# Storing half the channels of a residual stream one column later, in an eight-core Trainium2 kernel

## The chip, the cores and the metric

The kernel runs on all eight cores of one Trainium2 chip. Each core works alone on one of four batches (two cores per batch hold the same local layers), and nothing is exchanged between cores in the part that concerns us. Times are device microseconds of the slowest core; smaller is better. Engines are named TensorE (PE), VectorE (DVE), ScalarE (ACT), GpSimd (POOL) and SyncE (SP), which here issues the loads.

## The reference, cut to what matters

The network has eight stages on x of 4 x 512 x 128: cross attention, experts, a pointer attention, the local layers, and four more. The local layers are six pairs of an attention over windows of 32 tokens with 16 heads of 64, and a gated feed-forward of 341 channels with a LayerNorm. Each of both halves of a layer reads its input through a token shift: channels 0 to 63 of the token itself, channels 64 to 127 of the token before it.

```python
def shift_tokens(t):
    a, s = jnp.split(t, 2, -1)
    s = jnp.pad(s, ((0, 0), (1, 0), (0, 0)))[:, :-1]
    return jnp.concatenate([a, s], -1)
...
for i in range(DEPTH):
    x = attn_layer(shift_tokens(x), Wqkv[i], q_scale[i], k_scale[i], Wo[i]) + x
    x = ffn_layer(shift_tokens(x), ln_g[i], ln_b[i], W1[i], b1[i], W2[i], b2[i]) + x
```

## The kernel before

All matrices are kept with channels on the 128 partitions and the 512 tokens along the columns. In the local layers the tokens are cut into two halves of 256 (TS). One half of one layer is a stream; there are 12 of them, stream i being layer i // 2 and half b = i % 2. A stream has two units, one for each group g of eight heads (u = 2i + g). The residual is the tile Y of 513 columns: column 0 is zero, token t is column t + 1.

A unit goes through these steps, each named by a letter and a number. P0 to P3 project q and k of two blocks of 128 tokens (L812, 128x512 into banks 4 and 5), P4 and P5 project v, P6 to P9 transpose the finished q and k (L821). In between ScalarE squares each projection (L905), VectorE multiplies it with two rotary tables (L995) and sums the squares (L998, L1001, L1003), GpSimd adds the rotated halves (L1057), ScalarE takes the root (R, L898), and GpSimd scales (K, L1064). ScalarE evicts v (L909) and the transposes (L919). Attention of two heads n = 0 to 3 is S (scores, L759 and L766; VectorE L933, L937), X (exp, ScalarE L863), E (sum and reciprocal, VectorE L940, L942), the scaling by GpSimd (also X in its list, L1045), T (transposes L776, evicted by ScalarE L868), C (values, L793, two heads pairs at once), D (eviction, L873).

F0 to F7 are the rest of a stream: F0 the output projection (L832) and its sum into Y (L1010), F1 to F3 a LayerNorm (L117, L122, L129 on TensorE; L135 and L136 on ScalarE; L140 and L150 on VectorE; L145 on GpSimd; L885), F4 to F6 the three blocks of the gated layer (L848, L849; L889; L1022), F7 the second matrix (L853) and its sum into Y (L1026).

The shift is made by copies. `l1f_shift` writes the 256 shifted tokens into a tile of their own, L_SH ahead of P0 (step N of VectorE's list) and L_SF within F0: 64 partitions straight (L965), 64 partitions from one column earlier (L968, or L970 and L971 for b = 1). Since the other half of the tokens can already have been updated, the last column of half 0 is kept in BND (L967) and half 1 takes it from there. Step N for b = 0 also makes the four rotary tables of the next layer (`l1f_tables`, L958), ahead of the shift.

The order is written out by hand. ORDER holds for each engine one list that runs once per stream i; a step "3P0" is step P0 of unit 2i + 3, "2F4" on TensorE and ScalarE is F4 of stream i (VectorE's list before the change has the same digits; a list may be turned round the loop by one stream, so that its digits are two lower). Semaphores of each kind of step carry the dependences, and every engine goes through its list in order. SyncE's list, from line 1676 on, moves the values of each unit, and loads the next layer's weights when the last use of the old ones is counted.

## Time and profile before

| | us |
|---|---|
| median of 3 runs | 911.2 (907.64 to 914.27) |
| profiled execution | 909.69 |
| span of its slowest core, core 6 | 907.8 |
| spans of the others | 899.4 to 904.2 |
| TensorE busy in core 6 | 800.2 (88%) |
| VectorE, ScalarE, GpSimd busy | 593.6, 497.4, 377.0 |
| mean granted clock of TensorE, core 6 | 0.974 |

The span runs from the first to the last instruction of a core. Busy time is the union of an engine's instructions; TensorE's weight loads run beside its products. The idle time in square brackets of a timeline row is what lay ahead of that row on its engine, with what ended it. "issue" as releaser means that no instruction seen in the profile ended exactly there. A row with x4 merges several instructions, and a projection counts two.

### The profile page before, as it was taken

What the parts mean: (1) busy time and instruction counts of PE and PEld (TensorE: products, weight loads), DVE (VectorE), ACT (ScalarE), POOL (GpSimd) and SP (SyncE); (2) the same over time, 40 slices, a digit from 0 to 9 for tenths busy, and PEclk for the clock granted to TensorE, in tenths of its full rate; (3) what the DMA queues carried; (4) which work ended last, traced back from release to release, by engine and by line L of the source; (5) the groups of instructions that cost most, each with busy time, mean ns of one, the idle gap of its engine ahead of it and who ended that gap; (6) DMA issues with size and microseconds to landing.
All of it is one profiled execution on the core that took longest, in us unless ns stands there. A gap on an engine that the chain in (4) does not pass through costs nothing.

```text
span 907.8 us, 18191 instructions; the slowest of 8 cores (899.4 to 907.8 us)
## 1 busy us (share of the span) xinstructions
PE 800.2 (88%) x7099; PEld 504.0 (56%) x7108; DVE 593.6 (65%) x1196; ACT 497.4 (55%) x894; POOL 377.0 (42%) x468
## 2 busy tenths in 40 slices
PE   6889897689798989888998989798977899988998
PEld 5254365256465656555655656465665644653487
DVE  3428755587878888888878787878732444347544
ACT  2225212477677777767776777677733352125542
POOL 3005302675656565747565666656512400000000
PEclk9989899899999999999999999999969999999999
DMA  7400000022104111311211122102203200400000
GB/s 205 149 1 0 1 1 0 24 69 67 25 25 106 53 25 48 83 53 25 77 54 54 48 64 81 39 26 65 59 2 118 88 1 0 185 1 1 1 1 7
DMA packets 21265, 43.85 MB, mean 48 GB/s; under 512 B 7773, under 2 KB 11068, under 8 KB 20284
## 3 DMA queue, kind: packets, MB, share of 16 engines
q1 hardware_dynamic: 21180, 42.69, 15.9%
q8 instruction: 57, 0.93, 0.4%
q14 instruction: 28, 0.23, 0.1%
HBM read 31.54 MB, written 0.13 MB: 35 GB/s over the span
## 4 chain that ended last, share of the span: by engine, by line
PE 56%; DVE 23%; ACT 11%; issue 8%; POOL 1%; DMA 0%; ACTq 0%; another core or an unknown queue 0%; DVEq 0%; SPq 0%; POOLq 0%
PE PS L812 8%; DVE ARENA L995 5%; PE PS L832 5%; PE PS L1271 5%; PE PS L1266 5%; PE PS L161 5%; ACT ARENA L919 4%; DVE ARENA L998 4%; PE PS L793 3%; PE PS L848 2%; PE PS L117 2%; PE PS L424 2%; PE PS L849 2%; PE PS L282 2%; PE PS L776 2%
## 5 line engine op out<-in xcount | busy, mean ns | idle before, releaser
L812 PE MATMUL PS<-WQKV,ARENA 128*128 128x512 f32 x288 | 153.4, 635 | 28.6 <-issue 14.8
L1057 POOL TENSOR_TENSOR ARENA<-ARENA 128x256 f32<-128x256 f32 x192 | 135.4, 726 | 63.0 <-DVE ARENA L995 63.0
L145 POOL TENSOR_TENSOR LN_R<-LN_S,NHALF 128x2 f32<-128x2 f32 (+1 forms) x32 | 21.3, 676 | 318.2 <-DVE LN_S L140 318.1
L995 DVE TENSOR_TENSOR ARENA<-PS,ARENA 128x1024 f32<-128x1024 f32 x96 | 116.9, 1217 | 21.2 <-ACT ARENA L905 20.3
L1045 POOL TENSOR_TENSOR ARENA<-ARENA 128x384 f32<-128x384 f32 x96 | 80.1, 839 | 99.2 <-DVE ARENA L942 99.1
L1064 POOL TENSOR_TENSOR ARENA<-ARENA 128x512 f32<-128x512 f32 x96 | 98.0, 1043 | 3.6 <-ACT ARENA L898 1.7
L905 ACT ACTIVATE ARENA<-PS 128x512 f32<-128x512 f32 x96 | 57.2, 596 | 60.7 <-PE PS L812 60.7
L812 PEld LDWEIGHTS PS<-WQKV,ARENA 128*128 128x128 f32 x288 | 48.7, 193 | 69.9 <-issue 34.4
L821 PE MATMUL PS<-IDF,ARENA 128*128 128x128 f32 x384 | 62.6, 286 | 19.0 <-POOL ARENA L1064 18.6
L933 DVE TENSOR_REDUCE ARENA<-PS 128x4 f32<-128x384 f32 x96 | 51.5, 537 | 25.3 <-PE PS L766 24.7
L868 ACT ACTIVATE ARENA<-PS 128x512 f32<-128x512 f32 x96 | 56.9, 592 | 18.1 <-PE PS L776 17.2
L135 ACT ACTIVATE LN_Q<-PS 128x256 f32<-128x256 f32 (+1 forms) x32 | 11.9, 372 | 98.8 <-PE PS L117 98.7
L998 DVE TENSOR_REDUCE ARENA<-ARENA 128x8 f32<-128x512 f32 x96 | 64.8, 675 | 0.0
L821 PEld LDWEIGHTS PS<-IDF,ARENA 128*128 128x128 f32 x384 | 41.4, 141 | 39.1 <-POOL ARENA L1064 29.3
L937 DVE TENSOR_TENSOR ARENA<-PS,ARENA 128x384 f32<-128x384 f32 x96 | 53.6, 558 | 10.1 <-DVE ARENA L933 0.5
L940 DVE TENSOR_REDUCE ARENA<-ARENA 128x4 f32<-128x384 f32 x96 | 52.5, 547 | 9.0 <-ACT ARENA L863 8.7
L793 PE MATMUL PS<-ARENA,MOEW 128*64 128x64 f32 x1536 | 57.0, 229 | 0.8 <-ACT ARENA L868 0.8
L793 PEld LDWEIGHTS PS<-ARENA,MOEW 128*64 128x64 f32 x1536 | 50.2, 142 | 12.5 <-ACT ARENA L868 9.6
L161 PE MATMUL PS<-LN_W 128*128 128x128 f32 x418 | 56.6, 287 | 0.0
L919 ACT ACTIVATE ARENA<-PS 128x512 f32<-128x512 f32 x96 | 53.7, 588 | 2.6 <-PE PS L821 2.6
L863 ACT ACTIVATE ARENA<-ARENA 128x384 f32<-128x384 f32 x96 | 50.1, 522 | 9.1 <-DVE ARENA L937 8.2
L161 PEld LDWEIGHTS PS<-LN_W 128*128 128x128 f32 x418 | 53.1, 201 | 2.1 <-issue 1.2
(337 smaller groups left out, 1526.6 us busy)
## 6 DMA issues: line engine op xcount, KB each, us to landing
WQKV<-L1F_qkv SPq DMA_DIRECT2D x12, 768.0 KB, 4.6
MOEW<-MOEW SPq DMA_DIRECT2D x36, 256.0 KB, 3.4
MOEW<-L2F_w SPq DMA_DIRECT2D x2, 2048.0 KB, 11.5
MOEW<-L3F_w SPq DMA_DIRECT2D x2, 2048.0 KB, 12.0
...
```

The costliest lines, as they stand in the source:

```text
L161: pe.matmul(PS[:, bank, 0:P], CENTER, CENTER, start=True, stop=True)
L793: mm = pe.matmul(PS[half(v), PV_BANK + n, j * TS + t * P + r * QS:j * TS + t * P + (r + 1) * QS], values, L_PK[2 * n + j][:, r, v, t, :], ...
L812: pe.matmul(PS[:, proj_bank(p), :], L_SH[:, t * P:(t + 1) * P], W_QKV[:, g, q, :], start=True, stop=True).then_inc(p_proj, 1)
L821: mm = pe.transpose(PS[:, proj_bank(j), h * P:(h + 1) * P], L_QK[j][:, h * P:(h + 1) * P], IDF[:, :])
L868: act.activation(L_PK[n].rearrange("p r v t n -> p r (v t n)"), PS[:, PT_BANK:PT_BANK + 2, 0:2 * NTS * QS], ACT.Copy).then_inc(p_pte, 1)
L905: act.activation(L_SQ[p % 2], PS[:, proj_bank(p), :], ACT.Square).then_inc(p_sq, 1)
L919: act.activation(dst[:, 4 * g:4 * g + 4, t0:t0 + P], src, ACT.Copy).then_inc(p_tev, 1)
L995: dve.tensor_tensor(L_T12[p % 2].rearrange("p k (h d) -> p k h d", h=8), raw, both, ALU.mult).then_inc(p_t12, 1)
L998: dve.tensor_reduce(L_SS[:, 8 * p:8 * p + 8], L_SQ[p % 2].rearrange("p (h d) -> p h d", h=8), AX, ALU.add).then_inc(p_ss, 1)
L1045: pool.tensor_tensor(seen(n), seen(n), by_query(L_RS[n]), ALU.mult).then_inc(p_nrm, 1)
L1057: ins = pool.tensor_tensor(qk[:, :, v, :], t1[:, :, v, :], t2[:, :, 1 - v, :], ALU.add)
L1064: pool.tensor_tensor(qk, qk, along(L_RN[:, 8 * p:8 * p + 8], DH), ALU.mult).then_inc(p_qk, 1)
```

## The change

Y becomes two blocks of 257 columns, one for each half of the tokens. In block b, channels 0 to 63 of token t stand in column t and channels 64 to 127 in column t + 1. The slice of the first 256 columns (`tokens(b)`) is then the shifted input itself; TensorE reads it for the projections and for the LayerNorm. `l1f_shift`, L_SH, L_SF and their semaphores go. In exchange every instruction that writes or sums Y is cut into two, one for 64 partitions each (`channels(b)`): the LayerNorm's output at the start, F0, F7, and the final sum into X. The first column of the upper channels of block 1 must be the last of block 0 (`before(1)`, `last(0)`). Before each update of b = 1 a copy puts there the value kept in BND, and after each update of b = 0 VectorE waits for its own sum and copies the last column to BND.

P0 now waits for the F7 of the same half one layer earlier (p_y), where it waited for the copies. Step N is left with the tables alone, and F1 waits for the sum of F0. The lists of all four engines are set anew. In the terms of the old digits: 2S0 goes ahead of 3P0, 2T1 behind the next 4P1; VectorE's tables 4N stand between 2F2 and 2F3 (as 2N between 0F2 and 0F3 in its list, which is turned round by one stream), its 1E steps no longer stand inside its four P; GpSimd has 2F2 ahead of 3K0; ScalarE has 3X1 and 3X2 ahead of 4P6 and two T steps, 2T1 and 2T2, in a row, as has TensorE.

```diff
--- before.py
+++ after.py
@@ -654,7 +654,7 @@
         QSPAN = QS + WIN
         TS, NTS = T // NS, NT // NS
         UNITS = DEPTH * NS * 2
-        Y = sb("Y", [P, T + 1])
+        Y = sb("Y", [P, NS * (TS + 1)])
         BND = sb("BND", [P, 2])
         WQKV = sb("WQKV", [P, 2 * 3 * T])
         W_QKV = WQKV[:, :].rearrange("p (g s n) -> p g s n", g=2, s=3)
@@ -675,7 +675,6 @@
                           for k in range(2)]
         l1_const, w_qkv, w_ff, w_qks = sem("l1_const"), [sem("w_qkv0"), sem("w_qkv1")], sem("w_off"), sem("w_qks")
         c = carver()
-        L_SH = c(TS)
         L_TAB = c(4 * NT * DH).rearrange("p (i t d) -> p i t d", i=4, t=NT)
         L_QT = c(NPAIR * T).rearrange("p (h n) -> p h n", h=NPAIR)
         L_KT = c(NPAIR * (WIN + T)).rearrange("p (h n) -> p h n", h=NPAIR)
@@ -687,13 +686,13 @@
         L_SQ = [c(T), c(T)]
         L_T12 = [c(2 * T).rearrange("p (k n) -> p k n", k=2) for _ in range(2)]
         L_QK = [c(T) for _ in range(2 * NTS)]
-        L_SF, L_XC, L_XG = c(TS), c(TS), c(TS)
+        L_XC, L_XG = c(TS), c(TS)
         L_H = [c(TS) for _ in range(3)]
-        (p_sh, p_proj, p_sq, p_t12, p_add, p_ss, p_rc, p_rn, p_qk, p_turn, p_tev, p_v, p_s, p_max,
-         p_exp, p_inv, p_nrm, p_pt, p_pte, p_pv, p_cx, p_out, p_y, p_sf, p_xg, p_ga, p_gelu, p_h, p_tab, p_pre) = [
+        (p_proj, p_sq, p_t12, p_add, p_ss, p_rc, p_rn, p_qk, p_turn, p_tev, p_v, p_s, p_max,
+         p_exp, p_inv, p_nrm, p_pt, p_pte, p_pv, p_cx, p_out, p_y, p_xg, p_ga, p_gelu, p_h, p_tab, p_pre) = [
             sem("p_" + n) for n in (
-                "sh proj sq t12 add ss rc rn qk turn tev v s max "
-                "exp inv nrm pt pte pv cx out y sf xg ga gelu h tab pre").split()]
+                "proj sq t12 add ss rc rn qk turn tev v s max "
+                "exp inv nrm pt pte pv cx out y xg ga gelu h tab pre").split()]
         p_early = [sem("p_early0"), sem("p_early1")]
         S_BANK, PT_BANK, PROJ, PV_BANK = 0, 2, 4, 6
         NJ, NV = 2 * NTS, NTS
@@ -704,13 +703,13 @@
 
 
         ORDER = {
-            "pe": "1S0 2P0 2P1 0T2 0C0 0T3 2P2 2P3 1S1 0C1 2P4 2P5 2P6 1S2 2P7 1T0 2P8 1S3 2P9 1T1 3P0 3P1 1T2 1C0 1T3 "
-                  "3P2 1C1 3P3 2F0 3P4 2S0 2F1 3P5 2F2 2S1 3P6 2F3 2S2 3P7 2F4 2F5 2T0 2F6 2S3 3P8 2F7 3P9 2T1",
-            "act": "0X0 1P5 0X1 0F3 0F4 1P6 0F5 0T0 0F6 1P7 0X2 1P8 1P9 0X3 0T1 2P0 0T2 1X0 2P1 0T3 2P2 2P3 0D0 2R 2P4 "
-                  "2P5 1X1 2P6 2P7 1X2 1T0 2P8 2P9 1X3 1T1 0D1 3P0 1T2 3P1 1T3 1D0 3P2 1D1 3P3 3R 3P4 2F1",
-            "dve": "1E0 2P1 2P2 2P3 1S1 1S2 1E1 1E2 1S3 1E3 3P0 3P1 3P2 3P3 2F0 2S0 2F2 2S1 2F3 2E0 2S2 2F4 2F5 2E1 2F6 "
-                  "2S3 2F7 2E2 4N 2E3 3S0 4P0",
-            "pool": "2K2 2K3 1X1 1X2 1X3 3P0 3P1 3P2 3P3 3K0 2F2 3K1 3K2 2X0 3K3 2X1 2X2 2X3 4P0 3X0 4P1 4P2 4P3 4K0 4K1",
+            "pe": "2P9 1T1 2S0 3P0 3P1 1T2 1C0 1T3 3P2 1C1 3P3 2F0 2S1 2F1 3P4 2F2 3P5 2F3 2S2 3P6 2F4 3P7 2F5 2F6 2S3 "
+                  "3P8 3P9 2F7 2T0 3S0 4P0 4P1 2T1 2T2 4P2 4P3 3S1 2T3 2C0 2C1 4P4 4P5 3S2 4P6 4P7 3S3 3T0 4P8",
+            "act": "1X3 1T1 3P0 0D1 1T2 3P1 1T3 3P2 1D0 1D1 3P3 3R 2X0 2F1 3P4 3P5 2X1 2F3 2F4 3P6 3P7 2F5 2F6 2X2 3P8 "
+                  "3P9 2X3 2T0 4P0 4P1 2T1 2T2 4P2 4P3 2T3 3X0 4R 4P4 2D0 4P5 3X1 3X2 4P6 4P7 3T0 4P8 4P9",
+            "dve": "1P0 1P1 1P2 1P3 0F0 0S1 0F2 2N 0F3 0S2 0F4 0E0 0E1 0F5 0F6 0S3 0E2 0F7 0E3 1S0 2P0 2P1 2P2 2P3 1S1 "
+                  "1E0 1S2 1E1 1E2 1S3 1E3 2S0",
+            "pool": "3P0 3P1 3P2 3P3 2F2 3K0 3K1 3K2 3K3 2X0 2X1 2X2 4P0 2X3 4P1 4P2 4P3 4K0 4K1 3X0 4K2 4K3 3X1 3X2 3X3",
         }
 
         def through_units(engine, attend, project, feed):
@@ -741,12 +740,27 @@
         def half(h):
             return slice(DH * (h % 2), DH * (h % 2) + DH)
 
+        def tokens(b):
+
+
+            return Y[:, b * (TS + 1):b * (TS + 1) + TS]
+
+        def channels(b):
+            at = b * (TS + 1)
+            return (slice(0, 64), Y[0:64, at:at + TS]), (slice(64, P), Y[64:P, at + 1:at + 1 + TS])
+
+        def before(b):
+            return Y[64:P, b * (TS + 1):b * (TS + 1) + 1]
+
+        def last(b):
+            return Y[64:P, b * (TS + 1) + TS:(b + 1) * (TS + 1)]
+
         def sub(r, size):
             return slice(r * size, (r + 1) * size)
 
         def l1f_tensor(pe):
             ln2_tensor(pe, LN_L1F, X)
-            pe.wait_ge(p_pre, 4)
+            pe.wait_ge(p_pre, 5)
 
             def attend(u, what, n):
                 g, b = u % 2, stream(u)
@@ -803,13 +817,14 @@
             if p < NP:
                 if p == 0:
                     pe.wait_ge(w_qkv[g], 16 * (i // NS) + 16)
-                    pe.wait_ge(p_sh, i + 1)
+                    if i >= NS:
+                        pe.wait_ge(p_y, 2 * (i - NS) + 3)
                     if u > 0:
                         pe.wait_ge(p_tev, NJ * u)
                 elif p >= 2:
                     pe.wait_ge(p_t12, NJ * u + p - 1)
                 t, q = (p // 2, p % 2) if p < NJ else (p - NJ, 2)
-                pe.matmul(PS[:, proj_bank(p), :], L_SH[:, t * P:(t + 1) * P], W_QKV[:, g, q, :], start=True, stop=True).then_inc(p_proj, 1)
+                pe.matmul(PS[:, proj_bank(p), :], tokens(i % NS)[:, t * P:(t + 1) * P], W_QKV[:, g, q, :], start=True, stop=True).then_inc(p_proj, 1)
             j = p - NP
             if 0 <= j < NJ:
                 pe.wait_ge(p_qk, NJ * u + j + 1)
@@ -832,8 +847,8 @@
                     mm = pe.matmul(PS[:, 7, 0:TS], WO[:, h, :], L_CX[:, h, :], start=h == 0, stop=h == NPAIR - 1)
                 mm.then_inc(p_out, 1)
             elif s == 1:
-                pe.wait_ge(p_sf, i + 1)
-                ln_tensor_center(pe, LN_BLOCKS + i, L_SF, TS)
+                pe.wait_ge(p_y, 2 * i + 2)
+                ln_tensor_center(pe, LN_BLOCKS + i, tokens(i % NS), TS)
             elif s == 2:
                 ln_tensor_var(pe, LN_BLOCKS + i, TS)
             elif s == 3:
@@ -921,8 +936,16 @@
         def l1f_vector(dve):
             dve.wait_ge(l1_const, 16 * 2)
             l1f_tables(dve, 0)
-            ln2_vector(dve, LN_L1F, X, Y[:, 1:T + 1])
+            for i, at in halves(T):
+                ln_vector_rs(dve, LN_L1F + i, bank=1 + i, **at)
+            for i in range(NS):
+                dve.wait_ge(ln_bc, LN_L1F + i + 1)
+                dve.wait_ge(ln_kept, LN_L1F + i + 1)
+                for rows, y in channels(i):
+                    ins = dve.tensor_tensor(y, LN_C[rows, i * TS:(i + 1) * TS], PS[rows, 1 + i, 0:TS], ALU.mult)
+                ins.then_inc(ln_out, 1)
             dve.wait_ge(ln_out, LN_L1F + 2)
+            dve.tensor_copy(before(1), last(0)).then_inc(p_pre, 1)
             dve.wait_ge(p_y, 1)
             dve.wait_ge(p_pre, 4)
 
@@ -943,12 +966,15 @@
 
             through_units("dve", attend, lambda u, what, n: l1f_project_vector(dve, u, what, n), lambda i, n: l1f_ff_vector(dve, i, n))
             dve.wait_ge(p_y, 2 * DEPTH * NS + 1)
-            dve.tensor_tensor(X[:, :], X[:, :], Y[:, 1:T + 1], ALU.add).then_inc(x_done, 1)
+            for b in range(NS):
+                for rows, y in channels(b):
+                    ins = dve.tensor_tensor(X[rows, b * TS:(b + 1) * TS], X[rows, b * TS:(b + 1) * TS], y, ALU.add)
+            ins.then_inc(x_done, 1)
 
         def l1f_early_vector(dve):
 
             dve.wait_ge(l1_const, 16 * 2)
-            dve.memset(Y[:, 0:1], 0.0).then_inc(p_y, 1)
+            dve.memset(before(0), 0.0).then_inc(p_y, 1)
             dve.tensor_copy(BANDS[:, :], BANDS32[:, :]).then_inc(p_pre, 1)
 
         def l1f_tables(dve, l):
@@ -958,31 +984,12 @@
                 dve.tensor_tensor(L_TAB[:, k, :, :], ROPE[:, k, :, :], over(QKS[:, k, :], NT), ALU.mult).then_inc(p_tab, 1)
             dve.wait_ge(p_tab, 4 * l + 4)
 
-        def l1f_shift(dve, b, use, dst, done):
-
-
-            y0 = 1 + b * TS
-            dve.tensor_scalar(dst[0:64, :], Y[0:64, y0:y0 + TS], 1.0, None, ALU.mult)
-            if b == 0:
-                dve.tensor_copy(BND[64:P, use:use + 1], Y[64:P, TS:TS + 1])
-                dve.tensor_scalar(dst[64:P, :], Y[64:P, 0:TS], 1.0, None, ALU.mult).then_inc(done, 1)
-            else:
-                dve.tensor_copy(dst[64:P, 0:1], BND[64:P, use:use + 1])
-                dve.tensor_copy(dst[64:P, 1:TS], Y[64:P, y0:y0 + TS - 1]).then_inc(done, 1)
-
         def l1f_project_vector(dve, u, what, p):
             i, b = u // 2, stream(u)
             if what == "N":
-                if i >= 1:
-                    dve.wait_ge(p_proj, NP * u)
-                    dve.wait_ge(p_sh, i)
-                if i >= NS:
-                    dve.wait_ge(p_y, 2 * (i - NS) + 3)
-                if b == 0:
-                    if u > 0:
-                        dve.wait_ge(p_t12, NJ * u)
-                        l1f_tables(dve, i // NS)
-                l1f_shift(dve, b, 0, L_SH, p_sh)
+                if b == 0 and u > 0:
+                    dve.wait_ge(p_t12, NJ * u)
+                    l1f_tables(dve, i // NS)
                 return
             if p < NJ:
                 t, q = NTS * b + p // 2, p % 2
@@ -1004,14 +1011,16 @@
 
         def l1f_ff_vector(dve, i, s):
             l, b = i // NS, i % NS
-            y = Y[:, 1 + b * TS:1 + (b + 1) * TS]
             if s == 0:
                 dve.wait_ge(p_out, 2 * i + 1)
-                dve.tensor_tensor(y, y, PS[:, 7, 0:TS], ALU.add).then_inc(p_y, 1)
-                dve.wait_ge(p_y, 2 * i + 2)
-                if i:
-                    dve.wait_ge(p_sf, i)
-                l1f_shift(dve, b, 1, L_SF, p_sf)
+                if b:
+                    dve.tensor_copy(before(b), BND[64:P, 1:2])
+                for rows, y in channels(b):
+                    ins = dve.tensor_tensor(y, y, PS[rows, 7, 0:TS], ALU.add)
+                ins.then_inc(p_y, 1)
+                if b == 0:
+                    dve.wait_ge(p_y, 2 * i + 2)
+                    dve.tensor_copy(BND[64:P, 1:2], last(b))
             elif s == 2:
                 ln_vector_rs(dve, LN_BLOCKS + i, TS)
             elif s == 3:
@@ -1023,8 +1032,14 @@
                                          in1=L_H[m][0:mw, :], op0=ALU.add, op1=ALU.mult).then_inc(p_h, 1)
             else:
                 dve.wait_ge(p_out, 2 * i + 2)
-                dve.scalar_tensor_tensor(out=y, in0=PS[:, 6, 0:TS], scalar=B2[:, 0:1], in1=y,
-                                         op0=ALU.add, op1=ALU.add).then_inc(p_y, 1)
+                if b:
+                    dve.tensor_copy(before(b), BND[64:P, 0:1])
+                for rows, y in channels(b):
+                    ins = dve.scalar_tensor_tensor(out=y, in0=PS[rows, 6, 0:TS], scalar=B2[rows, 0:1], in1=y, op0=ALU.add, op1=ALU.add)
+                ins.then_inc(p_y, 1)
+                if b == 0:
+                    dve.wait_ge(p_y, 2 * i + 3)
+                    dve.tensor_copy(BND[64:P, 0:1], last(b))
 
         def l1f_pool(pool):
             pool.memset(L_KT[:, :, 0:WIN], 0.0).then_inc(p_pre, 1)
```

## Rows read from the trace of the kernel before

**Rows 1.** Busy time by engine in one layer: us, busy (instructions), clock, DMA

```profile
318.00:403.50 85.50, 76.40 (x904) 49.87 (x904) 69.64 (x135) 62.79 (x108) 53.39 (x66) 1.00 0.20 56
```

**Rows 2.** Waits of TensorE in one layer, 403.5 to 489: us, times, longest

```profile
PE PS L821 <- POOL ARENA L1064: 2.9, 2, 1.5
PE PS L812 <- issue: 2.9, 2, 2.3
```

**Rows 3.** Timeline of TensorE over one stream: start, us, line, [idle before, releaser]

```profile
318.76 1.96 PE L812 MATMUL PS<-WQKV,ARENA 128*128 128x512 f32 x4 [2.30 <-issue]
...
321.04 1.15 PE L793 MATMUL PS<-ARENA,MOEW 128*64 128x64 f32 x32
...
330.31 0.66 PE L821 MATMUL PS<-IDF,ARENA 128*128 128x128 f32 x4 [1.46 <-POOL ARENA L1064]
...
335.04 1.96 PE L812 MATMUL PS<-WQKV,ARENA 128*128 128x512 f32 x4
...
341.90 3.62 PE L832 MATMUL PS<-ARENA,WO 128*128 128x256 f32 x16
...
347.20 0.70 PE L117 MATMUL PS<-ARENA,LN_W 128*128 128x256 f32 x2 [0.28 <-DVE ARENA L971]
...
356.59 1.56 PE L853 MATMUL PS<-ARENA,W 128*128 128x256 f32 x6
...
360.51 1.95 PE L812 MATMUL PS<-WQKV,ARENA 128*128 128x512 f32 x4 [0.58 <-issue]
```

**Rows 4.** Timeline of VectorE in the same stream: start, us, line

```profile
315.91 2.06 DVE L958 TENSOR_TENSOR ARENA<-ROPE,QKS 128x256 f32<-128x256 f32 x4
318.01 0.28 DVE L965 TENSOR_SCALAR ARENA<-Y 64x256 f32<-64x256 f32 x1
318.31 0.15 DVE L967 COPY BND<-Y 64x1 f32<-64x1 f32 x1
318.38 0.28 DVE L968 TENSOR_SCALAR ARENA<-Y 64x256 f32<-64x256 f32 x1
...
328.46 0.35 DVE L1003 RECIPROCAL ARENA<-ARENA 128x32 f32<-128x32 f32 x1
...
346.01 0.76 DVE L965 TENSOR_SCALAR ARENA<-Y 64x256 f32<-64x256 f32 x1
...
346.86 0.28 DVE L971 COPY ARENA<-Y 64x255 f32<-64x255 f32 x1
```

**Rows 5.** Groups of VectorE by line and shape, whole span: busy us, mean ns

```profile
L1026 DVE SCALAR_TENSOR_TENSOR Y<-PS,B,Y 128x256 f32<-128x256 f32 x12 | 5.8, 485 | 7.5 <-PE PS L853 7.5
...
L1596 DVE TENSOR_TENSOR ARENA<-PS,ARENA 1x512 bf16<-1x512 f32 x8 | 5.4, 680 | 0.3
...
L1010 DVE TENSOR_TENSOR Y<-Y,PS 128x256 f32<-128x256 f32 x12 | 5.1, 424 | 16.9 <-PE PS L832 16.9
...
L946 DVE TENSOR_TENSOR X<-X,Y 128x512 f32<-128x512 f32 x1 | 0.7, 693 | 0.0
```

**Rows 6.** Chain of work that ended last, same stream: start, us, what

```profile
319.89 0.60 ACT ARENA L905
```

**Rows 7.** Timeline of ScalarE, next layer: table load and two copies

```profile
415.28 1.28 ACT L863 ACT_TABLE_LOAD   x1
...
417.01 1.07 ACT L919 ACTIVATE ARENA<-PS 128x512 f32<-128x512 f32 x2
```

**Rows 8.** Timeline of GpSimd, same layer: P, the four K, LayerNorm row

```profile
409.43 1.40 POOL L1057 TENSOR_TENSOR ARENA<-ARENA 128x256 f32<-128x256 f32 x2 [0.19 <-DVE ARENA L995]
...
414.44 4.04 POOL L1064 TENSOR_TENSOR ARENA<-ARENA 128x512 f32<-128x512 f32 x4
...
434.60 0.70 POOL L145 TENSOR_TENSOR LN_R<-LN_S,NHALF 128x2 f32<-128x2 f32 x1 [2.74 <-DVE LN_S L140]
```

**Rows 9.** Timeline of TensorE at the first layer boundary

```profile
231.92 3.65 PE L812 MATMUL PS<-WQKV,ARENA 128*128 128x512 f32 x4 [2.30 <-issue]
```

**Rows 10.** Timeline of TensorE in the drain of the last stream

```profile
667.75 1.97 PE L793 MATMUL PS<-ARENA,MOEW 128*64 128x64 f32 x32
...
673.80 6.29 PE L832 MATMUL PS<-ARENA,WO 128*128 128x256 f32 x16 [0.79 <-ACT ARENA L873]
```

## The prediction

> **What bounds the kernel now.** First the spans of the cores, in the table above: core 6 is the slowest at 907.8 us, and all rows are its. The profiled execution took 909.7 us and the median of the runs is 911.2, so 1.9 us lie outside the span and the median is 1.5 above. The sum is made in differences and goes on both.
>
> Second, the busy time by stage [rows 1]. The local layers run from about 150 to 695 us, and the full layers in their middle look alike: in one of 85.5 us TensorE is busy 76.4, VectorE 69.6, ScalarE 62.8, GpSimd 53.4. No engine is full. TensorE is the fullest and its list sets the pace, so what can be won is its waits. Third, those waits in one such layer [rows 2]: behind the normalised q and k of GpSimd (L1064) it waits 2.9 us, behind "issue" on the projection 2.9; the other five rows are 1.1 and less.
>
> Fourth, the timeline of one stream on TensorE [rows 3]. I cut a stream (half of one layer) in two. Half B goes from the projection of group 0, 2P0 at 318.76, to that of group 1, 3P0 at 335.04: 16.28 us. Half A goes from there to the next stream at 360.51: 25.47. The projection at 360.51 waited 0.58; that at 318.76 waited 2.30, the extra 1.72 coming once a layer. VectorE's rows say why [rows 4]: four rotary table products end at 317.97, then come the three pieces of the shift, the last ending at 318.66, then the projection. So the "issue" wait is L_SH being made, with the tables ahead of it in the same N step. The period of a layer is 2 x (16.28 + 25.47) + 1.72 = 85.22.
>
> **Part 1, the copies go.** N loses 318.01 to 318.66 = 0.65 us for b = 0. F0 loses 346.01 to 347.14 = 1.13 for b = 1, where the first copy took 0.76 instead of 0.28 [rows 4]. F0 for b = 0 and N for b = 1 are about as long as that. There are 24 shifts, so some 24 us of VectorE work go. On TensorE's path they stand twice a stream: ahead of P0 and ahead of F1.
>
> **Part 2, what comes in.** Each update of Y is now two instructions on 64 partitions and still 256 columns. Rows say that fewer partitions save nothing: 1 x 512 took 680 ns and 128 x 512 took 693 [rows 5]. So L1010 costs 2 x 0.42 and L1026 2 x 0.48, each with a one-column copy of 0.15 (for b = 1 ahead of the sum, on the path; for b = 0 behind it, off it). Do the pairs overlap? The copy at 318.38 begins 0.07 after the 0.15 one at 318.31, both on partitions 64 up. But that at 318.31 begins 0.30 after the 0.28 one on partitions 0 up [rows 4]. So a step to the other half has no overlap: F0 takes 0.42 + 0.03 + 0.42 = 0.87 and F7 takes 1.00, and b = 1 adds 0.18. The Trainium skill (VectorE: DVE Perf Modes, Two Vector instructions with no wait between them) has the same as a rule: an instruction whose operand starts in another quadrant than the last one's is held until all earlier ones are finished. Without it a pair would be about 0.1 shorter, some 2 us over the twelve streams; the rule speaks against this edit, and the trace agrees with it by the 0.30. VectorE's account per layer: out 0.65 + 3 x 1.13 = 4.0; in 0.9 + 1.0 for the second halves and 0.6 for the small copies, 2.5. It gains 1.5 of 69.6, which alone is nothing.
>
> **Part 3, the lists.** I walk the new order with the start-to-start times of the old one, read from the 40-odd rows of this stream, of which [rows 3] has the first, the last and some between: P 0.95 (1.05 before another kind), transposes of q and k 0.58, S 0.54, T 0.40, C 1.08, F0 3.45, F1 0.53, F2 0.43, F3 0.60, F4 and F5 0.95, F6 1.02, F7 1.40. From L812's start to what follows on ScalarE is 1.13 (318.76 to 319.89) and its square 0.60; a P step of VectorE is 1.13 + 0.59 = 1.72 and the square sum and reciprocal end 0.7 behind the last [rows 4, 6]. ScalarE's table load is 1.28, its copies 0.59, or 0.48 each in a row, GpSimd's P 1.41, its K 1.01 each, its F2 0.70 [rows 7, 8].
>
> Half A, from 3P0: ... 3P3, then 2F0 at 6.85, end 10.3 as before. 2S1 fills to 10.85. F0's sums begin 3.65 behind F0's start, at 10.5, so 2F1 starts at 11.4 (b = 0) or 11.6: it waits 0.65. 2F2 at 12.95; its row goes to GpSimd at 13.7, ahead of the K's, which therefore end at 15.4, 16.4, 17.4, 18.4; 3P6 starts at 15.6, just served. 2F3 at 14.4, 2F4 at 16.35 (wait 0.2), 2F6 18.8, 2F7 21.5, 2T0 and 3S0 to 23.85. F7's sums begin 1.60 behind F7's start and take 1.00 or 1.18: 4P0 starts at 24.25 (b = 0) or 24.4. The tables (4N) stand between 2F2 and 2F3 on VectorE, from 13.55 to 15.6, where 2F3 would be due at 15.1: 0.4 once a layer instead of 1.72. If this cover is gone they cost their 2.06.
>
> Half B, from 4P0: T1 ends at 2.3, but T2 needs T1's eviction, which stands behind the square of P1: T2 at 3.25, a new wait of 0.95. P3 at 4.8, S1, T3, C0, C1, P4 at 8.95, P5 9.9, S2 10.9. VectorE no longer does 1E inside its four P steps, ends them at 9.45 (10.06 before), so K0 is done at 10.85 and 4P6 at 11.4 waits for nothing: the 1.46 at 330.31 is gone. S3 at 12.65. 4P8 needs 4P6's eviction; ScalarE has after 4P5 (to 11.65) a table load, 3X1, 3X2, so that eviction ends at 14.4: 0.8 of waiting. 4P9 15.0, T1, then 4S0 behind the eviction of 4P9 at 16.35; next P0 at 16.9. B holds 2T1 and 4S0 more than before and still takes only 0.6 more, A holds them less and takes 1.15 less.
>
> Queues: no DMA moves on SP's list. Its waits are for V, F0, F7 and the last projection of a group, as before, each most of a stream ahead of the load's use, and they shift with these by under 2 us. ScalarE's list has the same six table loads a stream. The wait p_y at P0 is for F7 two streams back, except that it is the last thing TensorE did; that is the 0.35 counted in A.
>
> **Sum.** New layer: 24.25 + 0.4 + 24.4 + 2 x 16.9 = 82.85 against 85.22, minus 2.37; from the first projection of stream 1 to that of stream 11 lie five of these: minus 11.8. At 231.92 four projection rows took 3.65 instead of 1.96, the granted clock having fallen from 2.4 to 1.2 GHz behind the 2.30 wait [rows 9]: minus 1.7, as the largest new gap is 0.95. Start of the stage: the LayerNorm output is four instructions instead of two (1.8 instead of 0.96) and a copy with its wait 0.2, but GpSimd's memsets held the copies until 152.9 and the shift's 0.7 goes: minus 0.5. End: X is added in four pieces. Rows of 693 for 512 columns and 424 for 256 give 0.43 each, 1.8 with gaps; with F7's pair 2.3 for 1.17, and 0.18 for the column copy, less what F1 gains: plus 1.7, taken in full. The last stream's drain I leave as it is; there C0 took 1.97 and F0 6.29 at half clock [rows 10], and the order in it is nearly the same. Total: minus 12.3. The profiled time becomes 897.4, the median 898.9; I take 899.
>
> Bounds: VectorE pair overlap 0 or 0.1 (2 us). The three new waits (0.65, 0.95, 0.8) come from rows of other neighbours; each may be off by 0.2, all one way 0.6 x 11 = 6.6. So the likeliest case has 892 to 906.
>
> **Rivals.** (a) The LayerNorm chain slips. F2 to F4 is a chain over four engines with GpSimd's K's now behind it, and 3P6, 3P7 hang on the K's. For it: 3P6 has 0.15 us of slack. Each 0.5 us late in A costs 5.5 over eleven streams: 904 to 908, no change to be told. (b) Slower: ScalarE in half B. 3X1 and 3X2 stand ahead of 4P6 in its order, and 3X2 waits for VectorE's 3S2, which waits for TensorE's 3S2. I have that done 0.8 us early. Beyond it each us goes straight to 4P8, 4P9, 4S0, the next P0. From 1.9 us late it has eaten the gain; at 2.8 late, 2.0 x 11 - 12.3 = 10 slower, 921. Against it: VectorE, busy 81%, has room there. (c) The copies were off the path and the gain is the tables' alone: 1.3 x 5 = 6.5, with the clock's 1.7 and the tail's 1.7 cancelling: 905. For it: VectorE's relief is 1.5 a layer. Against it: P0 starts 0.10 behind the last copy's end [rows 3, 4]. (d) More: the drain's gaps shorten enough for the clock to stay at 2.4 GHz. C0, C1 and F0 then give 0.8 + 0.8 + 2.8: 894 or less, to 888.
>
> **Chances.** Forecast 0.54, (a) 0.16, (b) 0.07, (c) 0.10, (d) 0.13. A measurement of this kernel tells about 1% from no change, 9.1 us. Faster than 902.1: most of the forecast (0.52) and (d), 0.65. Within: (a), (c) and the rest, 0.28. Slower than 920.3: 0.07 with all of (b). Range: 887, where (d) ends, to 909, above (a) and (c); outside stay (b) and the ends of the others.
>
> **What would show it.** On TensorE the 2.30 before b = 0's first projection is gone, the layer is near 82.9, L821 behind L1064 falls from 1.46 to near nothing, T (L776) shows a new wait near 0.95 behind ScalarE's L868, 4P8 one of 0.8 behind L919. Y's updates come in pairs 0.45 and 0.51 apart. A period above 84.3 means (a) or (c); K waits that stay mean VectorE was not freed; T and L919 waits above 2 together mean (b). The clock at the first table stream should be 1.00.

## The result, and the profile after

| | before | after |
|---|---|---|
| median, us | 909.98 (906.27 to 914.27) | 905.85 (900.46 to 950.71) |
| profiled execution | 909.69 | 907.53 |
| span of the slowest core | 907.8 (core 6) | 905.4 (core 3) |
| TensorE busy in it | 800.2 | 808.3 |

The ratio after/before is 0.9954, 95% interval 0.9935 to 0.9973: 4.1 us gained where 12 were forecast. In some executions the cores of one die run at a lower clock and take longer (the 950.71 is one); the ratios, and all medians of the experiments, leave them out.

First the spans of the cores of the changed kernel, with their mean granted clock:

```profile
core 0: 895.9 us, clock 0.970
core 1: 891.9 us, clock 0.971
core 2: 889.0 us, clock 0.975
core 3: 905.4 us, clock 0.960
core 4: 891.5 us, clock 0.971
core 5: 902.1 us, clock 0.962
core 6: 901.0 us, clock 0.960
core 7: 888.8 us, clock 0.975
```

Before, the eight lay between 899.4 and 907.8. Now five are at 889 to 896, and three at 901 to 905 with a lower clock. The slowest counts. So the timeline of each core was cut at the last sum into X of each stage (us, by differences of end times; the last column ends with the last instruction of an engine, some 2.1 us before the span does):

| | arrival | local layers | cross attention | experts | all behind |
|---|---|---|---|---|---|
| before, median of cores | 144.7 | 545.6 | 18.0 | 68.6 | 124.6 |
| before, core 6 | 147.3 | 547.1 | 18.0 | 68.6 | 124.6 |
| after, median of cores | 144.0 | 532.8 | 19.6 | 68.6 | 124.6 |
| after, core 3 | 149.0 | 533.4 | 23.5 | 72.7 | 124.6 |

The local layers gained 12.8, and two stages that the change doesn't touch lost 1.6 on five cores and 9.6 on cores 3, 5 and 6. (1.6 all in the cross attention; 9.6 is 5.5 there and 4.1 in the experts' stage.) Core 3 also arrives 1.7 later than core 6 did before.

Inside the stage the layers came out near the forecast. TensorE over one stream of a layer of the changed kernel, core 3, to be held against [rows 3]:

```profile
395.60 1.96 PE L827 MATMUL PS<-WQKV,Y 128*128 128x512 f32 x4 [0.18 <-issue]
...
398.83 0.46 PE L790 MATMUL PS<-IDF,ARENA 64*128 64x64 f32 x8 [0.88 <-ACT ARENA L883]
...
410.25 1.11 PE L836 MATMUL PS<-IDF,ARENA 128*128 128x128 f32 x8 [0.75 <-ACT ARENA L934]
...
412.60 1.98 PE L827 MATMUL PS<-WQKV,Y 128*128 128x512 f32 x4
...
419.48 3.62 PE L847 MATMUL PS<-ARENA,WO 128*128 128x256 f32 x16
...
424.20 0.70 PE L117 MATMUL PS<-Y,LN_W 128*128 128x256 f32 x2 [0.57 <-DVE Y L1019]
```

VectorE in the same stream, the two updates of Y in pairs, each behind its one-column copy:

```profile
423.13 0.15 DVE L1017 COPY Y<-BND 64x1 f32<-64x1 f32 x1 [0.37 <-PE PS L847]
423.29 0.85 DVE L1019 TENSOR_TENSOR Y<-Y,PS 64x256 f32<-64x256 f32 x2
...
435.62 0.15 DVE L1036 COPY Y<-BND 64x1 f32<-64x1 f32 x1
435.79 0.98 DVE L1038 SCALAR_TENSOR_TENSOR Y<-PS,B,Y 64x256 f32<-64x256 f32 x2
```

And the waits of TensorE from 403 to 486, one layer; those of [rows 2] were 2.9 and 2.9 at the top:

```profile
PE PS L790 <- ACT ARENA L883: 1.8, 2, 0.9
PE PS L836 <- ACT ARENA L934: 1.5, 2, 0.7
PE PS L117 <- DVE Y L1019: 1.0, 2, 0.6
PE PS L863 <- ACT ARENA L900: 0.9, 2, 0.7
PE PS L827 <- issue: 0.7, 2, 0.5
```

Half B takes 412.60 - 395.60 = 17.00 in this stream and 16.83 in the other; half A takes 24.27 in the stream with the column copies (F0 to F7 of b = 1) and 24.45 in the one with the tables: a layer of 82.55 against 85.2. The 2.30 ahead of the projection is gone, the K wait too, and at the first layer boundary the four projections take 1.95 at full clock where [rows 9] had 3.65:

```profile
230.49 1.95 PE L827 MATMUL PS<-WQKV,Y 128*128 128x512 f32 x4 [0.18 <-issue]
```

What went wrong stands at the stage's end. TensorE on core 3, from the last feed-forward steps into the cross attention:

```profile
671.39 1.19 PE L863 MATMUL PS<-ARENA,W 128*128 128x256 f32 x2 [1.30 <-ACT ARENA L900]
...
675.79 1.06 PE L864 MATMUL PS<-ARENA,W 128*85 128x256 f32 x2
677.93 1.56 PE L868 MATMUL PS<-ARENA,W 128*128 128x256 f32 x6 [1.08 <-DVE ARENA L1031]
682.49 2.08 PE L117 MATMUL PS<-X,LN_W 128*128 128x256 f32 x4 [2.99 <-DVE X L971]
...
686.75 1.87 PE L122 MATMUL PS<-LN_W,LN_Q 128*128 128x1 f32 x8
688.48 2.05 PE L161 MATMUL PS<-LN_W 128*128 128x128 f32 x8
```

The same steps on core 2, one of the five:

```profile
669.50 1.56 PE L868 MATMUL PS<-ARENA,W 128*128 128x256 f32 x6 [1.08 <-DVE ARENA L1031]
674.05 2.07 PE L117 MATMUL PS<-X,LN_W 128*128 128x256 f32 x4 [2.99 <-DVE X L971]
...
677.93 1.05 PE L122 MATMUL PS<-LN_W,LN_Q 128*128 128x1 f32 x8
678.84 1.14 PE L161 MATMUL PS<-LN_W 128*128 128x128 f32 x8
```

And the kernel before, core 2:

```profile
687.91 1.56 PE L853 MATMUL PS<-ARENA,W 128*128 128x256 f32 x6 [1.08 <-DVE ARENA L1022]
690.78 1.13 PE L117 MATMUL PS<-X,LN_W 128*128 128x256 f32 x4 [1.30 <-DVE X L946]
```

The final sum into X is what TensorE waits for. In one instruction it left a wait of 1.30, and the four LayerNorm products took 1.13, at 2.4 GHz. In four it leaves 2.99, and they take 2.07, on all eight cores: the clock is at 1.2 GHz. On core 2 the clock is back at 677.93, where the eight narrow products take 1.05; on core 3 they take 1.87 and the clock stays low. The windows of core 3 (us, TensorE, its weight loads, VectorE, ScalarE, GpSimd busy, then the granted clock) show it low into the experts' stage:

```profile
650.00:690.00 40.00, 28.41 (x186) 22.20 (x178) 8.82 (x25) 11.58 (x23) 4.92 (x7) 0.67 0.14 53
690.00:706.00 16.00, 12.94 (x70) 9.68 (x69) 5.29 (x10) 1.66 (x3) 13.30 (x14) 0.82 0.40 161
706.00:720.00 14.00, 14.00 (x60) 12.20 (x61) 3.41 (x16) 3.08 (x7) 1.38 (x2) 0.62 0.00 0
```

### The profile page after: what moved, and what is told of

Its sections match the earlier page's. It is cut to its first block, busy times and chain, and to the rows that moved or that the text cites. A ratio compares the mean times of both kernels' runs of the same rounds, so it can differ in the third digit from the quotient of the medians.

```text
span 905.4 us, 18159 instructions; the slowest of 8 cores (888.8 to 905.4 us)
## 1 busy us (share of the span) xinstructions
PE 808.3 (89%) x7108; PEld 511.0 (56%) x7108; DVE 589.7 (65%) x1178; ACT 500.6 (55%) x894; POOL 375.3 (41%) x468
## 4 chain that ended last, share of the span: by engine, by line
PE 54%; DVE 23%; issue 9%; ACT 7%; POOL 6%; DMA 0%; SPq 0%; DVEq 0%; POOLq 0%; ACTq 0%
PE PS L827 7%; DVE ARENA L1002 6%; PE PS L161 5%; PE PS L1286 5%; PE PS L1281 5%; PE PS L807 4%; POOL ARENA L1079 3%; PE PS L863 2%; DVE ARENA L1005 2%; PE PS L790 2%; PE PS L864 2%; PE PS L129 2%; PE PS L424 2%; PE PS L282 2%; POOL ARENA L1072 2%
## 5 line engine op out<-in xcount | busy, mean ns | idle before, releaser
L827 PE MATMUL PS<-WQKV,Y 128*128 128x512 f32 x288 | 151.0, 626 | 11.3 <-DVE ARENA L1002 6.7
L1002 DVE TENSOR_TENSOR ARENA<-PS,ARENA 128x1024 f32<-128x1024 f32 x96 | 117.2, 1221 | 9.2 <-ACT ARENA L920 8.8
L920 ACT ACTIVATE ARENA<-PS 128x512 f32<-128x512 f32 x96 | 57.4, 598 | 60.3 <-PE PS L827 60.3
L827 PEld LDWEIGHTS PS<-WQKV,Y 128*128 128x128 f32 x288 | 46.7, 189 | 50.1 <-DVE ARENA L1002 22.4
L836 PE MATMUL PS<-IDF,ARENA 128*128 128x128 f32 x384 | 59.1, 288 | 12.8 <-ACT ARENA L934 8.2
L883 ACT ACTIVATE ARENA<-PS 128x512 f32<-128x512 f32 x96 | 57.7, 601 | 21.6 <-PE PS L790 21.6
L161 PE MATMUL PS<-LN_W 128*128 128x128 f32 x418 | 61.2, 302 | 0.0
L956 DVE TENSOR_REDUCE ARENA<-PS 128x4 f32<-128x384 f32 x96 | 51.9, 540 | 13.5 <-PE PS L780 12.2
L161 PEld LDWEIGHTS PS<-LN_W 128*128 128x128 f32 x418 | 57.7, 215 | 2.3 <-issue 1.2
L790 PE MATMUL PS<-IDF,ARENA 64*128 64x64 f32 x768 | 44.9, 236 | 13.5 <-ACT ARENA L883 13.0
L836 PEld LDWEIGHTS PS<-IDF,ARENA 128*128 128x128 f32 x384 | 42.8, 144 | 24.3 <-POOL ARENA L1079 18.3
L790 PEld LDWEIGHTS PS<-IDF,ARENA 64*128 64x128 f32 x768 | 32.1, 139 | 42.0 <-issue 25.5
L807 PE MATMUL PS<-ARENA,MOEW 128*64 128x64 f32 x1536 | 54.3, 228 | 0.7 <-ACT ARENA L883 0.7
```

What stands on the lines that cost most here:

```text
L161: pe.matmul(PS[:, bank, 0:P], CENTER, CENTER, start=True, stop=True)
L790: mm = pe.transpose(PS[:, PT_BANK + r, sub(c, QS)], L_P[n][half(r), c // NTS, c % NTS, :], IDF[half(r), half(r)])
L807: mm = pe.matmul(PS[half(v), PV_BANK + n, j * TS + t * P + r * QS:j * TS + t * P + (r + 1) * QS], values, L_PK[2 * n + j][:, r, v, t, :], ...
L827: pe.matmul(PS[:, proj_bank(p), :], tokens(i % NS)[:, t * P:(t + 1) * P], W_QKV[:, g, q, :], start=True, stop=True).then_inc(p_proj, 1)
L836: mm = pe.transpose(PS[:, proj_bank(j), h * P:(h + 1) * P], L_QK[j][:, h * P:(h + 1) * P], IDF[:, :])
L883: act.activation(L_PK[n].rearrange("p r v t n -> p r (v t n)"), PS[:, PT_BANK:PT_BANK + 2, 0:2 * NTS * QS], ACT.Copy).then_inc(p_pte, 1)
```

## The experiments

Theory E (end): the longer wait at the stage's end lets the clock fall, and the stages behind pay (the expectations call it theory A or A1). Rivals: the loss comes from the layout or the lists themselves; the gain of the stage belongs to one of the two alone; power or clock spent in the denser stage is taken back behind it whatever stands at its end. Idle products are 128x128 products of a constant whose result nobody reads.

**e1_warm_end.** The changed kernel with ten idle products in the wait at the end:

```diff
             through_units("pe", attend, lambda u, what, n: l1f_project(pe, u, what, n), ...)
+            keep_warm(pe, 10)
```

> The changed kernel with ten idle products (128x128, their result unused) on TensorE between the last F7 and the wait for the end of the local layers. Theory A: what the stages behind lost is the clock, which falls because TensorE idles 2.99 us there. Then the local layers keep their length (about 533 us), the next stage takes 18.0 us on every core instead of 19.6 or 23.4, the one behind it 68.6 instead of 68.6 or 72.8, all cores end within some 3 us of each other near 890, and the time is near 894 (14 to 17 below the kernel before). Theory B: the loss is weights that land later, or the wait of the four-piece sum itself. Then the two stages stay at 19.6 to 23.4 and up to 72.8 and the time stays near 905.

898.9 us, ratio 0.9883 (0.9846 to 0.9920). The end of the stage on its core 0:

```profile
675.25 2.39 PE L161 MATMUL PS<-LN_W 128*128 128x128 f32 x20
678.40 1.13 PE L117 MATMUL PS<-X,LN_W 128*128 128x256 f32 x4 [0.76 <-DVE X L972]
```

A product counts two in these rows, so the ten took 2.39. VectorE's sum takes as long as before; only TensorE's idling is filled, and the four products are back at 1.13. The cross attention takes 18.0 to 18.1 on all eight cores. So the 1.6 to 5.5 there hung on this one wait. One line brings the ratio from 0.9954 to 0.9883, and the time to what was forecast for the change alone. It isn't the 894 that was expected: the experts' stage is 66.9 to 68.6 on seven cores but 72.8 on one, the last part 129.6 and 129.8 on two, and the local layers take 535.3 to 535.6 on five cores instead of two. The last stands in the stage's first stream, ahead of anything that this edit touches: 35.0 to 35.1 us there on these five, 32.2 on the other three.

**e2_early_half.** The same end attacked on VectorE: the two pieces of the final sum for tokens 0 to 255 go ahead of the last F7.

```diff
+                if i == DEPTH * NS - 1:
+                    dve.wait_ge(p_y, 2 * i + 1)
+                    for rows, y in channels(0):
+                        dve.tensor_tensor(X[rows, 0:TS], X[rows, 0:TS], y, ALU.add)
```

> The changed kernel with the two pieces of the final sum for tokens 0 to 255 put ahead of the last F7, where VectorE is idle. Theory A: the local layers end 0.8 us earlier, TensorE's gap falls from 2.99 to about 2.15, nearer to the 1.31 of before, and fewer cores lose the clock: time 897 to 903. If the length of the gap made no difference (theory B), only the 0.8 us: 905.

902.6 us, ratio 0.9947 (0.9915 to 0.9979). The wait is 2.12 instead of 2.99, but on five cores the products behind it still take 2.07, at 1.2 GHz; on the other three they take 1.13 to 1.40. The cross attention took 20.6 to 23.1 on all eight. A wait of 2.12 was not short enough. The time lies in the range that was expected, but the ratio is that of the changed kernel (0.9954) within the noise, so no gain is shown.

**e3_y_old_lists** and **e4_copies_new_lists** take the change apart. The first is the changed kernel with the four old lists. The second is the kernel before with the new lists, its copies as a step 2M of VectorE's own behind 0F7, so that the tables move without them. VectorE's new list, without and with that step:

```diff
-            "dve": "... 0F6 0S3 0E2 0F7 0E3 1S0 2P0 ..."
+            "dve": "... 0F6 0S3 0E2 0F7 2M 0E3 1S0 2P0 ..."
```

> The new layout of Y without copies, but all four lists as before. Each theory of the inner layers: if the gain is mostly the waits that new lists remove, the layer is near 84.2 (only the shift's part of the two projection waits, 0.58 and 0.6, and some of F1's go; the tables' wait of 1.7 and the K wait of 1.46 stay). If the copies were the gain, the layer is near 83. End of the stage as in the changed kernel, so the two stages behind stay slow on some cores and the time is 907 to 914, no better than before.

> The copies and the tiles of before with the new lists; the shift for P0 is a step of its own behind F7 in VectorE's list, the tables stay between F2 and F3. If the lists alone carry the gain, the layer is near 83.5 (the shift of 0.65 to 1.13 comes back on the path to P0 and F1, less the 0.5 of each second piece). The final sum is one instruction again, so the stages behind take 18.0 and 68.6 on all cores: with theory A the time is 897 to 901, below the changed kernel though it has the copies; with theory B it is above it.

The layout with the old lists: 915.6 us, ratio 1.0070 (1.0044 to 1.0095), slower than before and than the 907 to 914 expected, and the layer 85.22, not 84.2. The copies with the new lists: 902.5 us, ratio 0.9919 (0.9888 to 0.9951), with a layer of 83.33. The waits of TensorE in one layer of the first, 403 to 488.2:

```profile
PE PS L827 <- DVE ARENA L1002: 3.1, 3, 1.3
PE PS L836 <- POOL ARENA L1079: 1.7, 2, 1.5
PE PS L790 <- POOL ARENA L1060: 0.7, 2, 0.5
```

The 2.3 of P0 did not go, it went on by one step. P0 no longer waits for VectorE's step N, but P2 waits for VectorE's rotary products of P0 (L1002), and those stand behind the tables as before: 1.1 before, 3.1 now. With the old lists the 24 us of copies are worth nothing over a layer: from one projection of group 1 to the next, the span that holds the tables takes 44.16 where it took 43.46, the other 41.06 where it took 41.74. With the new lists the new layout is worth 83.33 - 82.55 = 0.8 a layer. In e4 the waits of P0 and F1 are longer than in the changed kernel:

```profile
PE PS L812 <- issue: 1.5, 2, 0.7
...
PE PS L117 <- DVE ARENA L968: 0.7, 1, 0.7
PE PS L117 <- DVE ARENA L971: 0.7, 1, 0.7
```

Of the stage's 12.8, the lists alone bring 545.6 - 536.9 = 8.7, the layout 4.1 on top. At the end e4 keeps the old one-piece sum and its wait of 1.30. On five cores the clock was low there all the same: the four products took 1.97 to 2.07, the cross attention 19.6. On three it was not: the products took 1.13, the cross attention 18.0 on two, and 19.0 on the third, where the clock fell only at its end. What goes with it is the last step of F6 just ahead (L849 on 85 columns): 1.06, at 1.2 GHz, on the five, 0.59 to 0.68 on the three. So 1.30 is long enough if what stands ahead is slow already. The 18.0 expected on all cores did not come, and the sum in four is not the only cause: the new lists leave the last stream slower (80.2 us in the median from its first projection to the last sum, against 78.1 before with the same one-piece sum).

**e5_before_warm_end** and **e6_before_sum_in_four** put each half of the end into the kernel before. e5 adds the line of e1. e6 cuts the final sum:

```diff
-            dve.tensor_tensor(X[:, :], X[:, :], Y[:, 1:T + 1], ALU.add).then_inc(x_done, 1)
+            for b in range(NS):
+                for rows in (slice(0, 64), slice(64, P)):
+                    ins = dve.tensor_tensor(X[rows, b * TS:(b + 1) * TS], X[rows, b * TS:(b + 1) * TS],
+                                            Y[rows, 1 + b * TS:1 + (b + 1) * TS], ALU.add)
```

> The kernel before with the same ten idle products at the end of the local layers as the run that had them on the changed kernel. Control for it: in the kernel before, the stage behind takes 18.0 us and the next 68.6 on every core already, so keeping TensorE busy has nothing to give. Theory A: no change beyond 0.3%, 909 to 913. If the idle products help by themselves (a stage that gets faster for another reason), this kernel gains the same 0.6 to 0.8% as the changed one did: near 905.

> The kernel before with only its final sum X + Y cut into the four pieces (64 partitions, 256 columns) of the changed kernel. The local layers get 1.1 us longer and TensorE's idle time ahead of the next LayerNorm goes from 1.30 to about 2.4. Theory A1, the length of that gap decides the clock: the next stage goes from 18.0 to 19.6 or more on most cores and the time is 914 to 918. Theory A2, it is the state in which the drain leaves TensorE (in the kernel before the clock is back before the last F7, in the changed one not): the stage stays at 18.0 and the time is 911 to 912.

e6: 920.8 us, ratio 1.0107 (1.0075 to 1.0138), more than was expected. The stage takes 545.1 to 548.1, 1.5 more in the median. The cross attention takes 23.4 to 23.6 and the experts 72.1 to 72.3, on all eight cores. Its end on core 6:

```profile
691.81 0.59 PE L849 MATMUL PS<-ARENA,W 128*85 128x256 f32 x2
...
697.38 1.49 PE L117 MATMUL PS<-X,LN_W 128*128 128x256 f32 x4 [2.33 <-DVE X L948]
698.66 1.06 PE L161 MATMUL PS<-LN_W 128*128 128x128 f32 x4
```

A longer wait, with old lists and old layout, makes the whole loss: theory E, with no part of the change but the sum's four pieces. The step F6 ahead is at 2.4 GHz here (0.59), so the rival that only a slow drain lets the clock fall is out. e5: 913.8 us, ratio 1.0037 (1.0016 to 1.0058). Ten idle products where the clock was already good cost: 18.7, 70.3 and 126.0 in the three parts behind, 0.7, 1.7 and 1.4 more. The first follows from their length. They take 2.39 in a wait that was 1.31 long, so the next stage's first products start late, here on core 0:

```profile
688.68 2.39 PE L161 MATMUL PS<-LN_W 128*128 128x128 f32 x20
690.92 1.03 PE L117 MATMUL PS<-X,LN_W 128*128 128x256 f32 x4
```

So e1's gain is not one that idle products give to any kernel.

**e7_fused_end.** The changed kernel with everything but the last matrix added to X ahead of the last F7, and that matrix added in one instruction on all 128 partitions:

```diff
+                dve.scalar_tensor_tensor(out=X[:, TS:2 * TS], in0=PS[:, 6, 0:TS], scalar=B2[:, 0:1], in1=X[:, TS:2 * TS],
+                                         op0=ALU.add, op1=ALU.add).then_inc(x_done, 1)
```

**e8_warm_drain.** The kernel of e1 with 2 to 5 idle products more in each wait of the last unit's attention and the last stream's F0 to F7:

```diff
+        DRAIN = {"S2": 2, "S3": 5, "T1": 3, "T2": 5, "C1": 3}
+        DRAIN_F = {0: 3, 1: 4, 2: 2, 3: 4, 4: 5, 7: 4}
```

> The changed kernel with X + Y for both halves made ahead of the last F7, and F7's result added in one instruction of 128 partitions and 256 columns straight into X. Behind F7 there is 0.48 us of VectorE work instead of 2.9. The local layers end 2.3 us earlier (near 530.5) and TensorE's gap is near 0.6. Theory A1: the clock no longer falls there, the next stage takes 18.0: 895 to 898. Theory A2: the clock is low from the drain and the next stage starts slow in any case, 19 to 23: 898 to 903. Without any clock effect: 903.

> The changed kernel with the ten idle products at the end and 2 to 5 more in each gap of the last stream's drain (ahead of S2, S3, T1, T2, C1 of the last unit and of F0 to F4 and F7). If the drain's gaps cost the clock: C0, C1 take 1.1 instead of 1.97, F0 3.5 instead of 5.6 to 5.9, F4 to F6 3.0 instead of 5.1, so the local layers end 5 to 6 us earlier (near 528), the stage behind takes 18.0 on all cores and the time is 891 to 894. If the idle products themselves are late into the work behind them, each gap gives back 0.1 to 0.3 and half the gain goes: 895 to 897.

e7: 897.9 us, ratio 0.9871 (0.9833 to 0.9908), the total as expected. The stage takes 527.1 to 533.0 and the products behind it are back at 1.13, but on six cores the clock falls at the end of the cross attention instead: 18.3 to 19.0 there and 70.2 to 72.6 in the experts' stage, against 18.0 and 66.9 on the other two. e8: 893.8 us, ratio 0.9824 (0.9794 to 0.9854), the stage 529.0 to 530.3 and the cross attention 18.0 on all cores. The total is within the 891 to 894 expected, the stage 2 us above its 528.

**e9_fused_warm** joins both, with four products at the end. **e10_before_warm_drain** gives the kernel before the idle products of e8, the ten at the end too.

> The changed kernel with the last stream's sum folded as in the fused variant (everything but the last matrix summed ahead of it, the last matrix added in one 128x256 instruction straight into X), with the idle 128x128 products in the drain's waits, and 4 idle products (0.49 us at full clock) in the wait that is left at the end. Theory that the clock at the end of the local layers is what the stages behind pay for, and that both remedies act on that one cause: the wait at the end is already short (about 0.6 us), so this adds to the drain variant only the VectorE work that the fused sum takes off the end, some 1.5 us: local layers 528.5, cross attention 18.0, experts 67 to 68.6, total 892 to 895. Rival, that the two were separate gains and add: 895.0 less another 4 or more, below 891. Rival, that more idle products only draw power that is taken back in stages behind: 896 or above, with 70 or more in the experts' stage on some cores.

> The kernel before with exactly the idle products of the drain variant (in the last unit's waits, in the last stream's feed-forward steps, and ten at the end), nothing else. It tells how much of the drain variant's gain belongs to the idle products alone and how much needs the change. If the change's own gain of 12.6 us in the stage is real and independent, this comes out at 908 to 914 against 910 of before, since ten idle products at the end alone gave 914.3 there and the drain holds at most 1.5 us of slow rows; the stage stays at 543 to 545.5. Rival, that the idle products are what brings the time down whatever the layout and the lists: below 902.

e9: 892.3 us, ratio 0.9802 (0.9771 to 0.9832), the stage 525.1 to 527.9. Its four idle products took 1.05 at full clock, not 0.49: a product is 0.24 to 0.26, twice what the expectations of e9 and e11 reckon. The total came as expected but not its parts: the experts' stage takes 66.9 on cores 1 and 2 and 72.1 to 72.8 on the other six. The windows from the local layers' end into the experts' stage on core 0, where it is 72.3, show the next fall:

```profile
680.00:686.00 6.00, 5.14 (x44) 4.96 (x44) 3.69 (x6) 0.46 (x1) 6.00 (x5) 1.00 0.97 296
686.00:692.00 6.00, 3.78 (x9) 1.18 (x8) 1.35 (x4) 1.20 (x2) 5.13 (x4) 0.76 0.51 195
692.00:700.00 8.00, 8.00 (x39) 7.73 (x38) 1.16 (x4) 1.32 (x4) 1.38 (x2) 0.54 0.01 2
```

It sits in the last three waits of the cross attention, here on the same core:

```profile
686.93 1.13 PE L1146 MATMUL PS<-ARENA 77*128 77x512 f32 x2 [0.68 <-ACT ARENA L1160]
688.75 1.76 PE L1149 MATMUL PS<-ARENA,WQKV 128*128 128x512 f32 x2 [0.69 <-ACT ARENA L1163]
691.35 2.08 PE L117 MATMUL PS<-X,LN_W 128*128 128x256 f32 x4 [0.84 <-DVE X L1191]
```

e10: 911.0 us, ratio 0.9993 (0.9969 to 1.0018). The total was as expected, and again for another reason: the stage took 540.6 (543 to 545.5 expected), the two behind 19.5 and 72.1. Warm products in the drain are worth 5 us to the old kernel, and the fall one stage on took them back.

**e11_warm_all** and **e12_before_warm_all** fill those three waits too, in e9 and in e10:

```diff
+            if project:
+                keep_warm(pe, 4, bank=6)
             pe.wait_ge(c_pt, k + 1)
             ...
+                keep_warm(pe, 4, bank=6)
                 pe.wait_ge(c_cxs, 1)
                 ...
+                keep_warm(pe, 5, bank=6)
```

> The kernel with the fused sum and the drain's idle products, and 4, 4 and 5 idle 128x128 products (about 0.5, 0.5 and 0.6 us at full clock) in the last three waits of the cross attention behind the local layers, which are 0.68, 0.69 and 0.84 us long. In the run without them six of eight cores fell from 2.4 to 1.2 GHz there: granted clock 0.76 from 686 to 692 us and 0.54 from 692 to 700 on core 0, experts' stage 72.3 us there against 67.0 on cores 1 and 2, which stayed at full clock. Theory that the loss behind the local layers is a falling clock that starts in a wait, at whichever wait it happens to fall: all cores then show 18.0 and 67.0, spans 5.3 to 6 us shorter on the slowest core, total 886 to 888. Rival, that the fall is owed to what TensorE did before and idle products only move it on: 72 in the experts' stage or a stage behind longer by as much, total 891 to 893.

> The kernel before with the same idle products: drain of the local layers, ten at their end, and 4, 4 and 5 in the last waits of the cross attention. With the first two alone its local layers took 540.5 to 542 us instead of 545.6, but the stages behind took 19.4 and 72.2 instead of 18.0 and 68.6, and the time was the same as before. Theory of the falling clock in a wait: the stage stays at 541, the two behind take 18.0 and 67.0, total 904.5 to 907, some 5.5 under before; the difference to the same products on the changed kernel, some 18 to 19, is then what the change with a short end is worth. Rival, idle products only move the fall: 910 to 913.

e11: 889.8 us, ratio 0.9780 (0.9753 to 0.9807), the fastest. The cross attention is 18.0 on all cores, the experts 66.9 on four and 68.6 on four; the 72s are gone. What comes behind takes 126.0 to 127.7 on five cores instead of 124.6, so the theory is right on the place and 1.8 too hopeful on the total. e12: 906.8 us, ratio 0.9972 (0.9954 to 0.9990), at the upper end of what was expected; the stage takes 540.8, the two behind 18.7 and 68.6 where 18.0 and 67.0 stood in the expectation. The change with a short end is worth 906.8 - 889.8 = 17.0 us here, 14.0 of them in the stage; e11 has the fused sum and four products at the end where e12 has ten. With exactly the same idle products on both sides, e10 and e8, the change is worth 540.6 - 530.0 = 10.6 us in the stage.

## Why the prediction was wrong

**Right, with sizes.** The layer: 82.85 forecast, 82.55 measured. Half B 16.9, measured 17.00 and 16.83; half A 24.4 with the column copies and 24.65 with the tables, measured 24.27 and 24.45. New waits: T2 0.95 forecast and 0.88 measured, the transposes 0.8 and 0.75, F1 0.65 and 0.57, P0 0.35 and 0.49 (0.18 in the stream with the tables). The pairs of F0 and F7 at 0.87 and 1.00 took 0.85 and 0.98; there was no overlap, as [rows 4] had said. The clock at the first layer boundary gave its 1.7, the start its 0.5 (5.95 from X to the first projection against 6.45).

All together the stage was to shorten by 12.3 and shortened by 12.8, which is in part luck. From the first projection of stream 1 to that of stream 11 it gained 15.0 where 13.5 were forecast (core 3 against core 6: 412.7 and 427.7), and from there to the last sum it lost more than the 1.7: 2.2 on core 3 (80.4 and 78.2), 3.3 in the median.

**The step that failed** is the term "End: ... plus 1.7, taken in full", with the sentence behind it, "The last stream's drain I leave as it is". The time of the sum was right: the wait grew from 1.30 to 2.99, by 1.69. (The recorded "2.3 for 1.17" does not add up to the 1.7; 1.8 for the sum and 1.0 for F7's pair, 2.8 for 1.17, with 0.18 for the column copy does.) But the sum stopped there, and gave nothing to what stands behind the stage. TensorE was at 1.2 GHz at the start of the cross attention: plus 1.6 on five cores, plus 9.6 on three (5.5 and 4.1 on core 3). The time is that of the slowest of eight, so the 9.6 counts: on the slowest cores -13.7 in the stage, +9.6 behind it, +1.7 of later arrival, which gives the -2.4 between the two spans. The arrival stands ahead of what the change touches; over all runs and cores it lies between 139.7 and 149.2.

e6 shows that the longer wait alone is enough, and e1 that filling it removes the loss in the cross attention. e4 shows a second way to the 1.6: with the new lists the last stream ends at 1.2 GHz on five cores, and there the old wait of 1.30 was enough. How much of the 9.6 on the three cores is the wait's and how much the drain's is not shown: in e6 the full loss came on all eight cores with a wait of 2.33 and F6 at full clock. The prediction had the same effect in hand at [rows 9], where a wait of 2.30 had halved the clock, and used it only for the gap that closed. It did not ask it of the gap that it lengthened itself. The Trainium skill (TensorE: Matmul & The Clock Gate, Why this matters for your kernels) warns that a long idle gap between bursts of products puts the clock back to half rate. The trace agrees at 2.99 on every core, and the clock fell in shorter waits too (2.33 in e6).

**A second step that failed, without showing in the sum:** "On TensorE's path they stand twice a stream". The copies were not what P0's wait was made of. Taken off under the old lists they shorten the layer by nothing (85.22, e3), because the tables still stand ahead of L1002; the layout is worth 0.8 a layer once the lists have moved the tables (e4). Rival (c), that the copies are off the path and the gain is the tables' alone, is thus right on the copies in the old order. The new lists, which move more than the tables, brought 8.7 of the 12.8 without the layout; the prediction gave (c) 0.10 and 6.5 us.

**Rivals.** (a) and (b) did not happen: the layer stayed under 84.3, and the waits behind L883 and L934 sum to 3.3 a layer, 1.65 a stream, under the 2 that (b) was to show. (d) looked at the clock in the drain, and only upwards. e8 and e10 show that the potential is there: the stage at 530.0 against 532.8, and at 540.6 against 545.6. The forecast lacked its mirror image.
